# Reordering a fused attention and expert kernel: residual rows ahead of value shifts, a second product one unit later, weights in order of first use, separate buffers for the last group

## The chip, the core and the metric

The kernel runs on one core of one Trainium2 chip. The core has TensorE (PE, matmul; its weight loads are listed as PEld), VectorE (DVE), ScalarE (ACT), GpSimd (POOL) and SyncE (SP), each with an instruction stream of its own; streams meet at semaphores. Transfers are issued by SP, ACT or POOL and run on 16 DMA engines. The metric is the device time of one execution in microseconds (us), the median of the runs shown.

## What is computed

The input `x` has 8 sequences of 1024 tokens with 256 channels, in float32. Layer one is attention over 40 fixed distances to earlier tokens, with 16 heads of 16 channels, and a dense product pair; layer two sends each token to 2 of 16 experts.

```
xn = LN(x); q, k, v = split(xn @ qkv_w + qkv_b)
scores[n, j] = q[n] . k[n - OFFSETS[j]] / 4 + pos_bias[j];  -inf where n < OFFSETS[j]
out[n] = sum_j softmax_j(scores)[n, j] * v[n - OFFSETS[j]]   # OFFSETS: 0..32, 48, 64, 96, 128, 192, 256, 384
h = x + (out * sigmoid(xn @ gate_w + gate_b)) @ out_w + out_b
a = h + gelu(LN(h) @ fc1_w + fc1_b) @ fc2_w + fc2_b
y = LN(x + a)
p = softmax(y @ Wr + br); take the 2 largest experts, weights scaled to sum 1
e_k = gelu(LN(y @ W1 + b1) * g1 + be1) @ W2 + b2            # of the chosen experts
return LN(y + sum_k weight_k * e_k)
```

## The kernel before

The 8192 tokens are 64 tiles of 128. The **token phase** takes 4 tiles (a group) at a time in 16 passes (`one(i)` of each engine, i from 0 to 15), then an **expert phase** works through blocks of rows sorted by expert, and a **combine phase** adds the two expert rows and normalises. The change lies in the token phase.

Each engine's order of work is written out by hand; nothing reorders it. Pass i does the attention of group i, and, one pass later, the dense products of group i - 1 (`fed(i)`, i at least 1) and, two passes later, the routing of group i - 2 (`routing(i)`, i at least 2): choosing experts, counting places, and scattering the rows of `y` to their places in memory.

A pass has 8 units n of half a tile's heads. In unit n, PE writes the scores (`scores`, L549) into two banks, transposes the probabilities of unit n - 1 (`turn`, L558) and multiplies them with the values (`weigh`, L572); DVE adds the bias and takes the minimum (`biased`, L1147); ACT takes exponentials (L794) and copies the transposed tiles (`turned`, L801). Distances over 64 go another way: POOL multiplies queries and shifted keys (`products`, L960), PE sums them (`far_sums`, `far_turn`), ACT takes the exponential (`far_exponent`, L812), and POOL adds up the far values (`far_values`, L985 and L988) and makes the gate (`gate`, L967) when DVE has the denominators (`denominator`, L1164 and L1167). DVE then makes the output (`output`, L1172 and L1177), which PE transposes (`out_turn`) and projects (`out_proj`).

Between these, PE's three `lin` banks are used in turn in the order of the list `BODY`: first products (`f1`), second products (`f2`, `second_product`, L599, one per tile), the counts of routing (`count`, L622 to L626), the turned input of the next group (`input_turn`, `xT`) and its queries, keys and values. A bank is free when its reader is done; for `f2` that is DVE's `both_residuals` (L1202).

What the change touches:

- **Residual rows.** In each pass SP issues the next group's input, then the shifts of the values of tiles 2 and 3 (`shift_values`, L365, four transfers per tile, each tile waiting for its values), then the residual rows `x_res` (L435). POOL adds the bias to these (L1016) ahead of `far_values(i, 0)`.
- **The scatter.** POOL's `scatter(i - 2)` (L1001, 8 indirect transfers) stands behind `far_values(i, 1)`. `third_apply` (L1088), which normalises the next group's rows into the same buffer `y`, waits until it has landed:

```
dve.wait_ge(S["y_stored"][u], PRIMED + n * 16)
if not (isinstance(n, int) and n == 0):
    dve.wait_ge(S["yT_ready"], PRIMED + n * 2)
    dve.wait_ge(S["scattered"], n * (32 * NT))
norm_apply(2, y[:, u, 0:D], xx[:, u], u, "y_ready")
```

- **DVE in the last unit.** `third_apply` of tiles 0 and 1 stands at the end of unit 6; then `both_residuals` of tile 3 and the last `biased`; behind these the denominators and output of tile 2, the statistics, and `first_turned` (L1099), which copies the turned input out of the bank for PE's next queries (L489).
- **The start.** SP loads the input tiles, all constants and weights (20 loads on one semaphore, `w_loaded`), waits for them, stores the band of position biases to memory (L403, one transfer) and loads it back shifted into the tables `near` and `near0` (L409, four transfers). PE, ACT, POOL and DVE wait for all 20 loads, DVE also for the tables, ahead of its first statistics (L1082).
- **The end.** Behind the passes POOL scatters group 14, makes the reciprocal roots of group 15 (`norm`), clears `tail_rows` (L1057) and scatters group 15. DVE normalises group 15's four tiles (L1088), PE turns them, DVE routes them, PE counts (L622 to L626).

## Time and profile before

| | us |
|---|---|
| median of three runs | 2196.63 |
| lowest, highest | 2187.42, 2197.35 |
| the profiled execution's own time | 2196.83 |
| its span in the profile | 2194.9 |
| busy: PE | 1841.1 (84%) |
| busy: POOL | 1381.8 (63%) |
| busy: DVE | 1277.9 (58%) |
| busy: ACT | 1053.1 (48%) |
| first instruction of the first pass's scores on DVE | 76.42 |
| PE's first product in the expert phase | 1778.46 |

The span is cut into stretches that have different limits, so the busy shares are only averages. The time outside the span is 1.9 us. A matmul's end is modelled, so a busy PE is not a PE at its peak; where the granted clock is given as a mean of a stretch, 1.00 is 2.4 GHz and 0.50 is 1.2 GHz.

### The profile page before, as it was taken

What the parts mean: (1) busy time and instruction counts of PE and PEld (TensorE: products, weight loads), DVE (VectorE), ACT (ScalarE), POOL (GpSimd) and SP (SyncE); (2) the same over time, 40 slices, a digit from 0 to 9 for tenths busy, and PEclk for the clock granted to TensorE, in tenths of its full rate; (3) what the DMA queues carried; (4) which work ended last, traced back from release to release, by engine and by line L of the source; (5) the groups of instructions that cost most, each with busy time, mean ns of one, the idle gap of its engine ahead of it and who ended that gap; (6) DMA issues with size and microseconds to landing.
All of it is one profiled execution on the core that took longest, in us unless ns stands there. A gap on an engine that the chain in (4) does not pass through costs nothing. (4 is left out here: it accounts for less than half of the span.)

```text
span 2194.9 us, 49601 instructions
## 1 busy us (share of the span) xinstructions
PE 1841.1 (84%) x15623; PEld 1312.5 (60%) x15623; DVE 1277.9 (58%) x4915; ACT 1053.1 (48%) x2721; POOL 1381.8 (63%) x1930
## 2 busy tenths in 40 slices
PE   0789998989989998989998989999898659999920
PEld 0456574747565666656575747566665448888810
DVE  0454655556555565655656556555555347777768
ACT  0445454544545454545454544545453135555547
POOL 2475666748485857575766748485756236666678
PEclk9878999998989898988999988989897779999965
DMA  6111111111111111111111111111114454454468
GB/s 142 44 40 31 42 48 44 51 48 60 48 49 43 49 50 52 41 61 34 59 50 42 51 47 61 48 49 43 49 34 134 155 141 153 151 155 152 131 211 275
DMA packets 155089, 173.91 MB, mean 79 GB/s; under 512 B 24784, under 2 KB 143312, under 8 KB 154576
## 3 DMA queue, kind: packets, MB, share of 16 engines
q1 hardware_dynamic: 132176, 125.56, 19.5%
q0 software_dynamic: 13056, 35.73, 4.4%
q10 hardware_dynamic: 9600, 9.44, 1.3%
q8 instruction: 131, 2.15, 0.4%
q14 instruction: 126, 1.03, 0.2%
HBM read 80.05 MB, written 57.49 MB: 63 GB/s over the span
## 5 line engine op out<-in xcount | busy, mean ns | idle before, releaser
L1147 DVE CUSTOM_DVE_ANT_0 region<-s_ps,region,negmf 128x128 f32<-128x128 f32 x1024 | 288.0, 346 | 172.4 <-PE s_ps L549 166.0
L801 ACT COPY region<-t_ps 128x512 f32<-128x512 f32 x256 | 148.4, 580 | 397.5 <-PE t_ps L558 389.9
L794 ACT ACTIVATE region<-region,negm 128x128 f32<-128x128 f32 x1024 | 325.6, 393 | 23.6 <-DVE negm L1147 22.7
L489 PE MATMUL lin<-xn2T,w_f 128*128 128x512 f32 x512 | 235.7, 613 | 18.5 <-ACTq L759 18.5
L599 PE MATMUL lin<-w_f,tail_rows 128*128 128x256 f32 x1024 | 247.0, 397 | 0.0
L1016 POOL TENSOR_TENSOR x_res<-x_res,b_out 128x256 f32<-128x256 f32 x64 | 44.7, 726 | 315.5 <-DMA x_res<-in_L_attn_x 315.3
L960 POOL TENSOR_TENSOR region<-region 128x256 f32<-128x256 f32 x320 | 225.4, 737 | 14.2 <-ACT region L770 14.2
L572 PEld LDWEIGHTS o_ps<-region 128*64 128x64 f32 x4096 | 152.2, 148 | 130.3 <-ACT region L801 73.6
L572 PE MATMUL o_ps<-region 128*64 128x17 f32 x4096 | 176.8, 220 | 61.8 <-ACT region L801 51.6
L599 PEld LDWEIGHTS lin<-w_f,tail_rows 128*128 128x128 f32 x1024 | 196.7, 197 | 27.6
L988 POOL TENSOR_TENSOR facc<-facc,fprod 128x256 f32<-128x256 f32 x256 | 185.8, 726 | 20.1
L558 PE MATMUL t_ps<-cst,region 128*128 128x128 f32 x1024 | 176.2, 307 | 16.2 <-ACT region L794 16.2
L1001 POOL DMA_INDIRECT slot_rows<-y,slot_at x128 | 128.3, 1002 | 80.6 <-issue 44.0
L489 PE MATMUL lin<-region,w_in 128*128 128x512 f32 x256 | 155.5, 752 | 26.6 <-DVEq L1103 26.6
L489 PEld LDWEIGHTS lin<-xn2T,w_f 128*128 128x128 f32 x512 | 96.0, 195 | 133.6 <-issue 111.3
L1649 POOL DMA_INDIRECT expert_rows<-eeo,eindex x144 | 146.2, 1015 | 38.3 <-issue 33.7
L1629 ACT ACTIVATE egT<-eb_ps,gb_cols 128x128 f32<-128x128 f32 x288 | 116.2, 453 | 107.0 <-PE eb_ps L1593 107.0
L985 POOL TENSOR_TENSOR fprod<-region,pfar 128x256 f32<-128x256 f32 x256 | 164.8, 644 | 0.0
L558 PEld LDWEIGHTS t_ps<-cst,region 128*128 128x128 f32 x1024 | 122.7, 153 | 63.9 <-ACT region L794 34.3
L549 PE MATMUL s_ps<-region 32*64 32x128 f32 x4096 | 157.0, 295 | 0.3 <-DVE negm L1147 0.3
L849 ACT ACTIVATE tail_rows<-lin,col 128x512 f32<-128x512 f32 x128 | 88.0, 687 | 143.9 <-PE lin L489 143.9
L1583 PE MATMUL eh_ps<-region,xeT 128*128 x576 | 150.3, 384 | 0.0
(162 smaller groups left out, 3596.1 us busy)
## 6 DMA issues: line engine op xcount, KB each, us to landing
xe<-slot_rows SPq DMA_DIRECT2D x144, 128.5 KB, 2.1
crows<-expert_rows SPq DMA_DIRECT2D x32, 512.0 KB, 5.3
region<-region SPq DMA_DIRECT2D x143, 68.0 KB, 2.0
region<-in_L_attn_x SPq DMA_DIRECT2D x64, 128.0 KB, 2.3
x_res<-in_L_attn_x SPq DMA_DIRECT2D x64, 128.0 KB, 2.3
y_rows<-y SPq DMA_DIRECT2D x64, 128.0 KB, 1.7
region<-in_L_ffn_W SPq DMA_DIRECT2D x8, 1024.0 KB, 11.8
held<-y_rows SPq DMA_DIRECT2D x64, 128.0 KB
```

What stands on the lines that cost most here:

```text
L489: mm = pe.matmul(lin_bank(i, name, n)[:, 0:cols], l, r, start=(c == 0), stop=(c == len(lhs) - 1))
L549: mm = pe.matmul(s_ps[j][b * HALF:b * HALF + HALF, k * P:k * P + P], qm[row:row + ROW, e, c, q0:q0 + HALF], kT[row:row + ROW, c, k0:k0 + W ...
L558: mm = pe.transpose(t_ps[m % 2][:, k * P:k * P + P], prob[:, m % RINGS, k], ident)
L572: mm = pe.matmul(o_ps[b * HALF:b * HALF + HALF, at:at + VD], pT[:, r, k, b * HALF:b * HALF + HALF], vb[:, at:at + VD], start=True, stop=True)
L599: mm = pe.matmul(lin_bank(i, "f2", u)[:, 0:D], hT[:, m, u * P:u * P + P], w_f2[:, m], start=(m == 0), stop=(m == FF_TILES - 1))
L794: ins = act.activation(prob[:, r, k], sbias[:, r, k], ACT.Exp, bias=negm[:, u % 2, h:h + 1], scale=-1.0)
L801: act.copy(pT[:, m % RINGS].rearrange("p k q -> p (k q)"), t_ps[m % 2][:]).then_inc(S["pT_ready"], 1)
L960: ins = pool.tensor_tensor(prod[:, t % 2, k], qf[:, :, t * P:t * P + P], kT[:, :, at:at + P], ALU.mult)
L985: pool.tensor_tensor(heads(out), vd, wd, ALU.mult).then_inc(S["fstep"], 1)
L988: pool.tensor_tensor(facc[:], facc[:], fprod[:, j % 2], ALU.add).then_inc(S["fstep"], 1)
L1147: dve.tensor_tensor_reduce(sbias[:, r, k], s_ps[m % 2][:, k * P:k * P + P], bias[:, h], 1.0, negmf[:, u % 2, h:h + 1], ALU.add, ALU.min, n ...
L1583: mm = pe.matmul(h_ps[q][:, 0:HID], xeT[:, q, c], of(w1, e)[:, :, c].rearrange("p o h -> p (o h)"), start=(c == 0), stop=(c == KC - 1))
```

## The change

SP issues the residual rows of a pass ahead of the value shifts of tiles 2 and 3. PE's second product of tile 1 moves from unit 3 to unit 4, with its place in `BODY`; DVE's `both_residuals` and `third_stats` of tile 1 move to unit 5, and in unit 7 both halves of `first_turned` come ahead of the output and the statistics. The weights are loaded in the order of first use: nine loads on `w_loaded`, ten on `later_loaded` behind the bias tables, and the constants on `c_loaded`; the tables no longer hold DVE's statistics, and POOL's first `norm` comes ahead of its wait for weights. Of `near0` only the half that is not made by the corner mask is loaded. The rows `y` of group 15, their copies and their places get buffers of their own (`rows_of`; in the room of `w_in`), so `third_apply` of that group waits neither for the scatter nor for the store. The counts come from 5 matmuls instead of 8.

```diff
-BODY += [("vg", 2), ("vg", 3), ("f2", 0), ("count", 0), ("fs", 2), ("f2", 1), ("far", 2), ("oT", 0), ("ap", 0), ("fs", 3)]
+BODY += [("vg", 2), ("vg", 3), ("f2", 0), ("count", 0), ("fs", 2), ("far", 2), ("oT", 0), ("f2", 1), ("ap", 0), ("fs", 3)]
...
+    def rows_of(n):
+
+        return (y_last, y2_last) if n == ITER - 1 else (y, y2)
...
-    W_LOADS = 20
+    W_LOADS, LATER_LOADS = 9, 10
...
-        load(cst[:], a["consts"])
-        load(w_in[:, :, 0:3 * D], a["L0_attn_qkv_w"].rearrange("(c p) n -> p c n", p=P))
-        load(w_in[:, :, 3 * D:4 * D], a["L0_attn_gate_w"].rearrange("(c p) n -> p c n", p=P))
+        sp.dma_start(cst[:], a["consts"]).then_inc(S["c_loaded"], 16)
         load(g1c, a["L0_attn_ln1_g"].rearrange("(c p) -> p c", p=P))
...
+        sp.wait_ge(S["band_ready"], 3)
+        sp.dma_start(rep_dram, band[:].unsqueeze(1).to_broadcast([H, HALF, WIN + HALF])).then_inc(S["rep_stored"], 16)
...
+        for b in range(2):
+            sp.dma_start(near[b * HALF:b * HALF + HALF], shifted).then_inc(S["near_loaded"], 16)
+        for b in range(2):
+            sp.dma_start(near0[b * HALF:b * HALF + HALF, :, CORNER:WIN], shifted[:, :, CORNER:WIN]).then_inc(S["near_loaded"], 16)
+        load(b_out[:], bcast(a["L0_attn_out_b"]), "later_loaded")
+        load(w_out[:], a["L0_attn_out_w"].rearrange("(c p) n -> p c n", p=P), "later_loaded")
...
-            shift_values(i, (2, 3))
             for u in range(NT):
 
                 if fed(i):
                     sp.wait_ge(S["xx_ready"], (i - 1) * NT + (u + 1))
                 sp.dma_start(x_res[:, u], x_dram[bass.ds(i * NT + u, 1)].rearrange("o p d -> (o p) d")
                              ).then_inc(S["xr_loaded"][u], 16)
+            shift_values(i, (2, 3))
...
-            pe.matmul(bank[:, 0:NT * E], cst[:, C_TRI:C_TRI + P], flat, start=True, stop=False)
-            for d in range(1, NT):
-                pe.matmul(bank[:, d * E:NT * E], ones[:], flat[:, 0:(NT - d) * E], start=False, stop=(d == NT - 1))
-            for u in range(NT):
-                mm = pe.matmul(bank[:, NT * E:(NT + 1) * E], ones[:], both[:, u], start=(u == 0), stop=(u == NT - 1))
+            pe.matmul(bank[:, 0:(NT + 1) * E], cst[:, C_TRI:C_TRI + P], flat, start=True, stop=False)
+            for d in range(1, NT + 1):
+                mm = pe.matmul(bank[:, d * E:(NT + 1) * E], ones[:], flat[:, 0:(NT + 1 - d) * E], start=False, stop=(d == NT))
...
-                if n in (2, 3) and fed(i):
-                    second_product(i, i - 1, n - 2)
+                if n in (2, 4) and fed(i):
+                    second_product(i, i - 1, n // 2 - 1)
...
+        norm(0, 0, 0, NT, "mv1_ready", "eps1", "rstd1")
+        pool.wait_ge(S["c_loaded"], 16)
         pool.wait_ge(S["w_loaded"], 16 * W_LOADS)
...
         products(0, 0)
+        pool.wait_ge(S["near_loaded"], 64)
+        corner_mask(slice(0, 1))
         products(0, 1)
+        pool.wait_ge(S["later_loaded"], 16 * LATER_LOADS)
...
-        dve.wait_ge(S["w_loaded"], 16 * W_LOADS)
-        dve.wait_ge(S["near_loaded"], 64)
-
         def norm_stats(k, i, src, stats, out_ready, u):
...
-            dve.wait_ge(S["y_stored"][u], PRIMED + n * 16)
-            if not (isinstance(n, int) and n == 0):
+            if n < ITER - 1:
+                dve.wait_ge(S["y_stored"][u], PRIMED + n * 16)
                 dve.wait_ge(S["yT_ready"], PRIMED + n * 2)
+            if 0 < n < ITER - 1:
                 dve.wait_ge(S["scattered"], n * (32 * NT))
-            norm_apply(2, y[:, u, 0:D], xx[:, u], u, "y_ready")
+            norm_apply(2, rows_of(n)[0][:, u, 0:D], xx[:, u], u, "y_ready")
...
+        dve.wait_ge(S["w_loaded"], 16 * W_LOADS)
         for j in range(2):
             first_turned(PRO, j)
...
-                if n in (3, 4) and fed(i):
-                    both_residuals(i, i - 1, n - 3)
+                if n in (3, 5) and fed(i):
+                    both_residuals(i, i - 1, n // 2 - 1)
...
                 if n == 7:
+                    if more(i):
+                        first_turned(i, 0)
                     denominator(i, 2)
                     far_shifted(i, 3)
+                    if more(i):
+                        first_turned(i, 1)
+                    output(i, 2)
                     if fed(i):
                         third_stats(i, i - 1, 3)
-                    output(i, 2)
-                    if more(i):
-                        first_turned(i, 0)
                     second_stats(i, 1)
-            if more(i):
-                first_turned(i, 1)
             denominator(i, NT - 1)
```

PE, from the sums of tile 2's far distances in unit 3 to the scores of unit 5, in pass 2, before (`tail_rows` is also the room of the first products' result, so L599 is a second product; L572 is `weigh`, L549 the scores, L482 the output's turn):

```order
L558 MATMUL t_ps<-cst,region 128x128 x4
L572 MATMUL o_ps<-region 64x17 x8
L599 MATMUL lin<-w_f,tail_rows 128x256 x8
L572 MATMUL o_ps<-region 64x17 x8
L532 MATMUL lin<-cst,fs 128x80
L549 MATMUL s_ps<-region 64x128 x16
L558 MATMUL t_ps<-cst,region 128x128 x4
L482 MATMUL lin<-cst,og 128x128 x2
L558 MATMUL t_ps<-cst,region 128x128 x4
L572 MATMUL o_ps<-region 64x17 x16
L489 MATMUL lin<-w_out,oT 128x256 x2
L549 MATMUL s_ps<-region 64x128 x16
```

The same place of the changed kernel (L606 is the second product there, L579 `weigh`, L556 the scores):

```order
L565 MATMUL t_ps<-cst,region 128x128 x4
L579 MATMUL o_ps<-region 64x17 x16
L539 MATMUL lin<-cst,fs 128x80
L556 MATMUL s_ps<-region 64x128 x16
L565 MATMUL t_ps<-cst,region 128x128 x4
L489 MATMUL lin<-cst,og 128x128 x2
L565 MATMUL t_ps<-cst,region 128x128 x4
L579 MATMUL o_ps<-region 64x17 x8
L606 MATMUL lin<-w_f,tail_rows 128x256 x8
L579 MATMUL o_ps<-region 64x17 x8
L496 MATMUL lin<-w_out,oT 128x256 x2
L556 MATMUL s_ps<-region 64x128 x16
```

The second product left the place between the two groups of `weigh` in unit 3, ahead of the scores L549, and stands between those of unit 4, ahead of the projection L489 (L496).

DVE, behind the last `biased` of pass 2 (unit 7), before (L1161 to L1167 are the denominators, L1082 and L1085 statistics, L1172 and L1177 the output, L1099 `first_turned`):

```order
L1161 TENSOR_REDUCE dfar<-pfar 128x16
L1164 TENSOR_TENSOR dtot<-oc,dfar 128x16
L1167 RECIPROCAL rden<-dtot 128x16
L1155 TENSOR_TENSOR sfm<-sf,negm 128x80
L1082 BN_STATS bn<-xx 128x6
L1085 BN_AGGR mv<-bn 128x2
L1172 TENSOR_TENSOR osum<-oc,facc 128x256
L1177 TENSOR_TENSOR og<-osum,gden 128x256
L1099 TENSOR_SCALAR region<-lin,col 128x256 x2
L1082 BN_STATS bn<-x 128x6
L1085 BN_AGGR mv<-bn 128x2
L1099 TENSOR_SCALAR region<-lin,col 128x256 x2
```

The same place of the changed kernel (L1109 is `first_turned` there):

```order
L1109 TENSOR_SCALAR region<-lin,col 128x256 x2
L1171 TENSOR_REDUCE dfar<-pfar 128x16
L1174 TENSOR_TENSOR dtot<-oc,dfar 128x16
L1177 RECIPROCAL rden<-dtot 128x16
L1165 TENSOR_TENSOR sfm<-sf,negm 128x80
L1109 TENSOR_SCALAR region<-lin,col 128x256 x2
L1182 TENSOR_TENSOR osum<-oc,facc 128x256
L1187 TENSOR_TENSOR og<-osum,gden 128x256
L1092 BN_STATS bn<-xx 128x6
L1095 BN_AGGR mv<-bn 128x2
L1092 BN_STATS bn<-x 128x6
L1095 BN_AGGR mv<-bn 128x2
```

Both halves of `first_turned` moved ahead of the output and of both statistics; ahead of the second half stand only the denominators and one shift of far scores.

SP at the start, from the far biases to the shifted tables, before (`region<-band_rows` are the tables):

```order
L352 DMA farb<-in_pos_bias_rev 128x16x5
L352 DMA w_out<-in_L_attn_out_w 128x2x256
L352 DMA w_f<-in_L_attn_fc_w 128x2x1024
L352 DMA w_f<-in_L_attn_fc_w 128x8x256
L352 DMA w_r<-in_L_ffn_Wr 128x2x16
L399 DMA slot_rows<-cst 128x16x1
L403 DMA band_rows<-band 1024x1x192
L409 DMA region<-band_rows 64x16x128 x4
```

SP at the start of the changed kernel, from the constants to the tables:

```order
L384 DMA cst<-in_consts 128x716
L359 DMA col<-in_L_attn_ln_g 128x2x1
L359 DMA col<-in_L_attn_ln_b 128x2x1
L359 DMA w_in_room<-in_L_attn_qkv_w 128x2x768
L359 DMA col<-in_L_attn_qkv_b 128x2x1 x2
L391 DMA band_rows<-band 1024x1x192
L359 DMA farb<-in_pos_bias_rev 128x16x5
L359 DMA w_in_room<-in_L_attn_gate_w 128x2x256
L359 DMA b_vg<-in_L_attn_qkv_b 128x256
L359 DMA b_vg<-in_L_attn_gate_b 128x256
L401 DMA region<-band_rows 64x16x128 x2
L403 DMA region<-band_rows 64x16x64 x2
```

The band's store moved from behind all weights to the place behind the first norms, the query weights and their biases; the tables follow the nine first loads, and the weights of the later stages stand behind them.

## Rows read from the trace of the kernel before

**Rows 1.** The page, part 2: PE's granted clock in 40 slices, in tenths.

```profile
PEclk9878999998989898988999988989897779999965
```

**Rows 2.** Busy us by engine, PE's granted clock, DMA share in three stretches.

```profile
718.00:726.00 8.00, 7.50 (x77) 5.61 (x78) 5.65 (x28) 3.29 (x11) 7.36 (x11) 0.57 0.13 49
...
742.00:756.00 14.00, 10.75 (x89) 7.59 (x88) 11.18 (x39) 6.04 (x17) 12.80 (x20) 0.65 0.24 83
...
756.00:779.00 23.00, 21.13 (x124) 12.27 (x123) 14.19 (x48) 12.74 (x23) 14.53 (x23) 0.99 0.17 48
```

**Rows 3.** Timeline of PE: start, us, what ran [idle before <-releaser].

```profile
709.35 3.72 PE L599 MATMUL lin<-w_f,tail_rows 128*128 128x256 f32 x16
...
718.50 0.83 PE L572 MATMUL o_ps<-region 128*64 128x17 f32 x16 [1.70 <-ACT region L801]
...
721.27 1.99 PE L549 MATMUL s_ps<-region 32*64 32x128 f32 x32
...
752.01 3.78 PE L489 MATMUL lin<-region,w_in 128*128 128x512 f32 x4 [1.03 <-DVEq L1103]
```

**Rows 4.** The waits from 250 to 1600: us in total, times, longest.

```profile
POOL x_res L1016 <- DMA x_res<-in_L_attn_x: 259.2, 13, 21.2
...
DVE y L1088 <- DMA slot_rows<-y,slot_at: 58.6, 13, 6.0
...
PE lin L489 <- DVEq L1103: 23.2, 13, 2.9
```

**Rows 5.** Timelines of POOL, ACT and DVE in the pass from 700 us.

```profile
700.10 0.26 ACT L812 ACTIVATE pfar<-sfm 128x80 f32<-128x80 f32 x1
...
702.16 2.83 POOL L1016 TENSOR_TENSOR x_res<-x_res,b_out 128x256 f32<-128x256 f32 x4 [19.59 <-DMA x_res<-in_L_attn_x]
...
706.01 0.64 POOL L985 TENSOR_TENSOR facc<-region,pfar 128x256 f32<-128x256 f32 x1
...
708.72 0.25 DVE L1167 RECIPROCAL rden<-dtot 128x16 f32<-128x16 f32 x1
...
712.80 0.62 POOL L967 TENSOR_TENSOR gden<-eg,rden 128x256 f32<-128x256 f32 x1 [0.54 <-POOL facc L988]
...
738.05 0.96 POOL L1001 DMA_INDIRECT slot_rows<-y,slot_at  x1 [0.30 <-issue]
...
742.24 1.16 DVE L1088 TENSOR_SCALAR y<-xx,mv,rstd 128x256 f32<-128x256 f32 x2 [5.96 <-DMA slot_rows<-y,slot_at]
```

**Rows 6.** Timelines of SP, DVE, POOL and PE in the first 83 us.

```profile
37.77 4.81 SPq L409 DMA_DIRECT2D region<-band_rows  x4
...
51.31 0.43 DVE L1082 BATCH_NORM_STATS2 bn<-region 128x6 f32<-128x256 f32 x1 [48.02 <-DMA region<-band_rows]
...
57.63 1.00 DVE L1099 TENSOR_SCALAR region<-lin,col 128x256 f32<-128x256 f32 x2 [0.63 <-PE lin L498]
...
76.42 0.35 DVE L1147 CUSTOM_DVE_ANT_0 region<-s_ps,region,negmf 128x128 f32<-128x128 f32 x1 [0.45 <-PE s_ps L549]
...
51.40 1.89 POOL L942 TENSOR_TENSOR region<-region,cst 128x1024 f32<-128x1024 f32 x1 [19.59 <-DMA region<-band_rows]
...
82.96 0.65 PE L572 MATMUL o_ps<-region 128*64 128x17 f32 x16 [0.33 <-ACT region L801]
```

**Rows 7.** Transfers of the first 100 us; DMA share and GB/s of one stretch.

```profile
band_rows<-band SPq DMA_DIRECT2D x1, 768.0 KB, 10.6
...
19.00:23.00 4.00, 0.00 (x0) 0.00 (x0) 0.00 (x0) 0.00 (x0) 0.00 (x0) 1.00 0.95 335
```

**Rows 8.** Timeline of PE in the first pass, unit 4.

```profile
107.43 0.69 PE L482 MATMUL lin<-cst,og 128*128 128x128 f32 x2 [6.12 <-DVE og L1177]
```

**Rows 9.** Last group: normalisations (min/median/max ns), POOL's memset, counting matmuls.

```profile
L1088 DVE TENSOR_SCALAR y<-xx,mv,rstd x4: 396/406/3770, 1733.2 to 1737.6; 128x256 f32<-128x256 f32 x4
...
1733.66 3.53 POOL L1057 MEMSET tail_rows<- 128x4112 f32 x1
...
1751.31 1.87 PE L626 MATMUL lin<-both,ones 128*128 128x16 f32 x8
```

More of the change, by code:

```diff
@@ L275, in token_phase @@
     y2 = sb("y2", [P, NT, DW])
+    y_last, y2_last = (w_in_room[:, k * NT * DW:(k + 1) * NT * DW].rearrange("p (u d) -> p u d", u=NT) for k in range(2))
     yT = sb("yT", [P, KC, 2, P])
@@ L282, in token_phase @@
     one_hot = sb("one_hot", [P, 2, NT, E])
[L283 removed]
+    both = sb("both", [P, NT + 1, E])
     rwork2 = sb("rwork2", [P, 2, NT, E])
@@ L349, in _, with load @@
             sp.sem_inc(S["y_stored"][u], PRIMED)
-        def load(dst, src):
-            sp.dma_start(dst, src, allow_slow_non_contiguous=True).then_inc(S["w_loaded"], 16)
+        def load(dst, src, done="w_loaded"):
+            sp.dma_start(dst, src, allow_slow_non_contiguous=True).then_inc(S[done], 16)
         def load_tokens(j, u):
@@ L401, in _ @@
                      ).then_inc(S["xs_zeroed"], 16)
-        sp.wait_ge(S["band_ready"], 3)
-        sp.dma_start(rep_dram, band[:].unsqueeze(1).to_broadcast([H, HALF, WIN + HALF])).then_inc(S["rep_stored"], 16)
-        sp.wait_ge(S["rep_stored"], 16)
-        shifted = rep_dram.rearrange("h q x -> h (q x)")[:, HALF - 1:HALF - 1 + HALF * (WIN + HALF - 1)]
-        shifted = shifted.rearrange("h (q x) -> q h x", q=HALF)[:, :, 0:WIN]
-        for t in (near, near0):
-            for b in range(2):
-                sp.dma_start(t[b * HALF:b * HALF + HALF], shifted).then_inc(S["near_loaded"], 16)
         shift_values(0, (0, 1))
@@ L917, in _, with norm @@
             pool.sem_inc(S[name], PRIMED)
+        def norm(k, i, u0, u1, stats, done, ready):
+            pool.wait_ge(S[stats], i * NT + u1)
+            stand(pool, S["pool_held"])
+            pool.tensor_scalar(ve[k][:, u0:u1], mv[k][:, u0:u1, 1], EPS, None, ALU.add).then_inc(S[done], u1 - u0)
+            pool.wait_ge(S[done], i * NT + u1)
+            pool.tensor_tensor(rstd[k][:, u0:u1], ve[k][:, u0:u1], neghalf[:, u0:u1], ALU.pow).then_inc(S[ready], u1 - u0)
         pool.memset(kT[:, :, 0:HIST], 0.0).then_inc(S["hist_zero"], 1)
@@ L1278, in route_weights @@
                                    ALU.mult))
-            assert step(dve.tensor_tensor(both[:], one_hot[:, 0], one_hot[:, 1], ALU.add)) == BOTH_STEP
+            assert step(dve.tensor_tensor(both[:, 0:NT], one_hot[:, 0], one_hot[:, 1], ALU.add)) == BOTH_STEP
         def route_count(i, n, at=0):
@@ L1297, in route_place @@
             step(dve.tensor_reduce(slotf[:].rearrange("p u k -> p k u"), rwork2[:], AX.X, ALU.add))
-            if not (isinstance(n, int) and n == 0):
+            if 0 < n < ITER - 1:
                 dve.wait_ge(S["scattered"], n * (32 * NT))
-            for k, t in enumerate((y, y2)):
+            for k, t in enumerate(rows_of(n)):
                 at = C_DEST + k * TILES + n * NT
                 step(dve.tensor_copy(t[:, :, D], cst[:, at:at + NT]))
-            assert step(dve.tensor_copy(slot_at[:], slotf[:])) == SLOT_STEP
+            assert step(dve.tensor_copy((slot_at_last if n == ITER - 1 else slot_at)[:], slotf[:])) == SLOT_STEP
             tiles = slice(n * NT, n * NT + NT)
```

87 lines of the change are left out of this document (47 added, 40 removed).

## The prediction

> **What bounds the kernel now.** I read the page first. It shows that TensorE's (PE's) granted clock dips all through the passes [rows 1]. The page's chain of waits follows only the last 90 us, the combining at the end that this change leaves alone, so it can't price the edits. I therefore took the first 80 us, one pass of the sixteen (700 to 804 us) and the end of the token phase apart, with the waits and the timelines.
>
> In a pass PE is nearly full (7.50 of 8 us from 718 to 726 [rows 2]), and what it loses stands in two places. In unit 4 it waits 1.70 us for ScalarE's copy of a transposed tile, and runs the next stretch at a mean granted clock of 0.57; around the pass's end it waits again, and 742 to 756 us runs at 0.65 [rows 2, 3]. The two levels are 2.4 and 1.2 GHz, so part of each stretch was at half rate.
>
> Behind the end's waits stands a longer chain. GpSimd (POOL) sits idle for 259.2 us in 13 passes until the residual rows land [rows 4]; here from 682.6 to 702.16, though the exponentials that it needs next are there at 700.36 [rows 5]. It therefore finishes the far values of tile 0 late: the denominators are done at 708.97, its gate starts at 712.80. Everything on POOL up to the scatter follows without a pause, the last scatter is issued at 738.05, and VectorE (DVE), which must not overwrite `y` before the rows are out, stands until 742.24 [rows 5]: 58.6 us in 13 passes [rows 4]. DVE's later work is queued behind that, and PE waits for it before the next group's queries at 752.01 [rows 3], 23.2 us in 13 passes [rows 4].
>
> Before the first pass nothing runs until 51.31, when DVE's queue is let go by the bias tables [rows 6].
>
> **The change, part by part.** Times are of the profiled execution (2196.83 us, the median of three is 2196.63, so the sum holds for either).
>
> *Prologue.* Before, all weights, then the store of the band (10.6 us to land), then four table loads (37.77 to 51.31) stand in a row, and DVE's statistics, which need none of them, stand behind [rows 6, 7]. After, DVE waits only for the nine loads of first use before it moves the turned rows at L1099 (57.63 before). These lie with the band's store in one queue; the band, tenth in the queue, goes out near 6.4 (an estimate from the spacing of SP's issues), lands about 10.6 later at 17, and three loads of 0.5 MB lie behind it. I take 19.5. Bounds: 15, were the band no hindrance, and 27.2, when all twenty had landed before (the tables went out at 37.77, 10.6 behind the band, and the band behind the twenty). So this point moves by 57.6 - 19.5 = 38. The tables, issued at 17.5, need 13.5 as before, hence 31 to 33; DVE's first score step would come at 76.42 - 38 = 38.4, so they are hidden. If they came at 51 as before, the step would come near 53.7 and the gain would be 23. Not hidden is the corner mask (1.89 us [rows 6]), which now stands between two product groups on POOL. **36 us**, bounds 23 and 40.
>
> A rule speaks against this. The Trainium skill (DMA: Bandwidth & Descriptors, Queues, rings and completion order) says that on each DMA engine the descriptors of a queue are taken in ring order; so the first shifts of values would lie behind the ten later loads. The rows can price it alone: 2.6 MB at the 335 GB/s of 19 to 23 us [rows 7] are 8 us behind the tables, to about 41 to 45, against a first need near 45 (the first weighing, 82.96 before [rows 6], less 38). It costs 0 to 3 us, and pass 0's term has it.
>
> *Residual rows first (SP).* Four loads of 128 KB go ahead of eight shifts; both queues' issues stay the same in number. Their condition is a sum that POOL itself makes before it comes to them at 682.6 (702.16 less its 19.59 of waiting), so the rows have 18 us to land, and POOL adds them in time that it idles now. The far values start at 700.4 with the exponentials; their 6.25 us of work (706.01 to 712.26 now) end at 706.7, and the gate is then held by the denominators: 709.1 instead of 712.80, **3.7 us** here; over the passes 3.5. Behind it POOL's own work (29.4 us from the gate to DVE's step at 742.24) is unbroken, so the scatter and DVE's step move by the same amount [rows 5]. What is late next is POOL itself: the scatter stays the last to come.
>
> *Second product of tile 1 in unit 4 (PE).* Its 3.72 us at 709.35 leave unit 3 and stand where PE waited 1.70 [rows 3]. By hand: scores of unit 4 about 4 us earlier, at 709.7, output turn at 711.3 behind the gate's new time, product at 712.7 to 716.4, by when the copy is done; scores of unit 5 at 718.0 instead of 721.27, at full clock, and those of unit 6 about 5 earlier. But PE can't keep this: tile 3's second-product bank is freed by DVE behind the scatter wait, near 740.6, and PE, ready at 738.2, waits 2.4 us. So the edit alone is worth nothing where a scatter binds; it serves passes 0, 1 and 15.
>
> *DVE's order in the last unit.* Both turned halves come ahead of the outputs and statistics. PE's wait for them (1.03 in this pass, mean 1.8) goes; the last weighing then sets the queries, about 8.9 us behind DVE's step instead of 9.8 here and 10.5 with the mean wait: **1.6 us** a pass. Tile 3's statistics come later by 1 us, so POOL's far values of tile 3 end where they did; DVE reads them about 2 us later than that, so it stays hidden. The counting matmuls (16 to 10) shorten unit 3 and are inside the above.
>
> *Sum of a pass* (2 to 14): 3.5 + 1.6 = 5.1; 13 passes, **66 us**. From below: 3.5 if the order edit is worth nothing; from above 6.5, if the half-clock stretch [rows 2] shortens too.
>
> *Pass 0*: PE idles 6.12 us there for the output that waits for POOL [rows 8]; POOL now has its rows early: **6**, from 2 to 8. *Pass 1* has no scatter before it: unit 4's 3.3 (721.27 to 718.0) and the order's 1.6 are **5**. *Pass 15*: the gate's 3.5 and 1 more from unit 4, **4.5**.
>
> *End.* The new `y` buffers drop DVE's wait for the scatter, but the reciprocal roots stand behind the same scatter on POOL, so the first normalisation moves only from 1733.2 to 1732.7. That half microsecond matters: tile 1's took 3.77 us against a median of 0.41, beside POOL's memset from 1733.66 [rows 9]. Starting at 1733.1 it escapes, and PE's second turn comes 2.9 earlier. The count loses 6 of 16 matmuls at 0.23 (8 in 1.87 [rows 9]), 1.4. **4**, from 1.4 to 4.3.
>
> Total 36 + 6 + 5 + 66 + 4.5 + 4 = 121.5, so 2075 us. With all lower bounds about 2119, with all upper ones 2049.
>
> **Rivals.**
> 1. *The clock takes the pass's gain.* PE's waits move into one of 2.4 us and one of 1.2; a wait of 1.70 was followed by 8 us at 0.57 [rows 2, 3]. If the half-clock stretch at the end grows by 7 us, a pass loses 3.5 of its 5.1: 2121. For it: the longer wait. Against: unit 4's wait is gone, and before the end had as much idle in smaller pieces.
> 2. *Slower.* The same, but PE does not recover at all before the first products: then the 21 us of 756 to 779 take twice as long, a pass gains 5 and loses 21, 13 × 16 - 55 = 153 more: 2350. It decides from 17 us of added half clock a pass. Against: every stretch of dense products in the trace regains the full level (PEclk [rows 1]).
> 3. *The scatter doesn't move*, because its landing, 3.2 us behind the last issue, and not POOL's order sets it; then 13 × 1.6 = 21 stay of 66: 2120. Against: DVE's step follows POOL's last issue by about as much in the other passes too.
> 4. *Port meetings.* POOL's earlier work meets other DVE instructions, and one of the two stands still, as tile 1's normalisation did beside the memset [rows 9]. Such a meeting lasts as long as the other's instruction, 0.62 to 0.64 us for POOL's products [rows 5]; three on the path a pass are 2 us, 26 in all: 2101. Against: POOL and DVE overlap as much now. The Trainium skill (SBUF — State Buffer, Who interferes with whom) has it as a lock: VectorE in a two-port mode, or with two SBUF inputs against a GpSimd instruction that reads SBUF, and GpSimd take one port in turn, and who starts first holds it for the whole instruction; the memset's row agrees.
> 5. *More*: with full clock at the pass's end, 2049.
> 6. *No change*: the new waits for weights give the prologue's gain back and a pass stays as it is, 2190.
>
> **How the numbers follow.** Chances: forecast 0.60 (its own range 2049 to 2119), rival 1 0.13, rival 2 0.04, rival 3 0.09, rival 4 0.05, rival 5 0.06, rival 6 0.03. The range 2045 to 2130 leaves out rivals 2 and 6 and the tails of the rest, about 0.15. A measurement of this kernel tells about 0.5% (11 us) from no change: faster 0.93, same 0.03, slower 0.04.
>
> **What would show it.** Right: DVE's first L1099 step near 19.5 and first score step near 38; no wait of POOL for residual rows from pass 1 on; its gate of tile 0 within 0.3 us of DVE's reciprocal; no 1.70 us wait in unit 4; DVE's wait for the scatter still there and longer (near 7 us); no PE wait for turned rows before the queries; passes about 5 us shorter. Wrong: a half-clock stretch much longer than 14 us, a table load that DVE still waits for, or a gate held by something else than the denominators.

## The result, and the profile after

The changed kernel takes 2068.96 us (median of four, 2058.64 to 2071.93) where the kernel before takes 2194.08 (median of four): a ratio of 0.9419, 95% interval 0.9391 to 0.9448. 2075 was predicted. The profiled execution took 2071.93 us, its span is 2070.1 us, 124.8 less than before.

Cut at DVE's first score step of a pass (its first instruction on `s_ps` in that pass), the 124.8 us split like this. Each row is the difference of two start times in the two traces.

| stretch | before | after | gain | predicted |
|---|---|---|---|---|
| start to the first score step | 76.4 | 43.2 | 33.2 | 36 |
| pass 0 | 82.0 | 80.2 | 1.8 | 6 |
| pass 1 | 102.9 | 91.6 | 11.3 | 5 |
| passes 2 to 14 | 1335.9 | 1265.1 | 70.8 | 66 |
| pass 15 to the end | 597.7 | 590.1 | 7.6 | 8.5 |

**The clock.** The page's row of granted clocks answers to [rows 1]: the dips are fewer, not gone.

```profile
PEclk9799989899989899999989999999898599999965
```

**The start.** Timelines of SP, DVE, PE and POOL (start, us, what ran, idle before and its releaser), to be read beside [rows 6].

```profile
7.07 0.64 SPq L359 DMA_DIRECT2D farb<-in_pos_bias_rev  x1
7.75 8.69 SPq L359 DMA_DIRECT2D w_in_room<-in_L_attn_gate_w  x1
...
22.94 0.99 DVE L1109 TENSOR_SCALAR region<-lin,col 128x256 f32<-128x256 f32 x2 [13.54 <-DMA b_vg<-in_L_attn_gate_b]
...
43.22 0.35 DVE L1157 CUSTOM_DVE_ANT_0 region<-s_ps,region,negmf 128x128 f32<-128x128 f32 x1 [0.71 <-PE s_ps L556]
...
49.53 0.43 DVE L1092 BATCH_NORM_STATS2 bn<-region 128x6 f32<-128x256 f32 x1 [4.05 <-DMA region<-in_L_attn_x]
...
39.85 1.89 POOL L960 TENSOR_TENSOR region<-region,cst 128x1024 f32<-128x1024 f32 x1
...
41.68 1.10 PE L556 MATMUL s_ps<-region 32*64 32x128 f32 x32
...
45.22 1.92 PE L531 MATMUL lin<-region,cst 128*32 128x128 f32 x20 [2.43 <-POOL region L970]
```

DVE's first turned rows come at 22.94, not 19.5: they wait for the gate's biases, the last of the nine first loads. SP's issue of the gate weights, the second behind the band's store, took 8.69 us (0.43 to 0.70 for its neighbours), so the biases went out only behind it. The corner mask (39.85) does not hold the first score step: the scores that DVE waits for there start on PE at 41.68, ahead of the products that stand behind the mask. It is PE's next sums (45.22) that wait 2.43 us for those, so the mask costs in pass 0.

**A pass.** Timelines of POOL, DVE, ACT and PE in the pass that begins at 609.7 us, beside [rows 3, 5].

```profile
620.16 2.77 POOL L1029 TENSOR_TENSOR x_res<-x_res,b_out 128x256 f32<-128x256 f32 x4
...
639.78 0.64 POOL L995 TENSOR_TENSOR facc<-region,pfar 128x256 f32<-128x256 f32 x1 [15.90 <-issue]
...
647.82 0.25 DVE L1177 RECIPROCAL rden<-dtot 128x16 f32<-128x16 f32 x1
...
648.15 0.62 POOL L977 TENSOR_TENSOR gden<-eg,rden 128x256 f32<-128x256 f32 x1 [2.13 <-DVE rden L1177]
...
673.62 0.96 POOL L1011 DMA_INDIRECT slot_rows<-y,slot_at  x1 [0.30 <-issue]
...
676.34 1.23 DVE L1098 TENSOR_SCALAR y<-xx,mv,rstd 128x256 f32<-128x256 f32 x2 [6.09 <-DMA slot_rows<-y,slot_at]
...
683.20 0.27 ACT L821 ACTIVATE pfar<-sfm 128x80 f32<-128x80 f32 x1
683.37 0.58 ACT L810 COPY region<-t_ps 128x512 f32<-128x512 f32 x1
...
685.95 0.23 POOL L934 TENSOR_SCALAR ve<-mv 128x2 f32<-128x2 f32 x1 [2.04 <-DVE mv L1095]
...
694.54 0.62 POOL L977 TENSOR_TENSOR gden<-eg,rden 128x256 f32<-128x256 f32 x1 [0.24 <-POOL facc L998]
...
685.09 3.78 PE L496 MATMUL lin<-region,w_in_room 128*128 128x512 f32 x4
```

The residual rows are added at 620.16 with no wait, and the gate follows the reciprocal at 0.08 us (before: 3.6 as a mean). DVE still stands 6.09 us for the scatter, and PE goes into the queries at 685.09 without a wait. Two rows will matter below: ACT's copy at 683.37 stands right behind an exponential at 683.20 that needs POOL's far sum of tile 2, and POOL goes from its gate of tile 0 (648.15) to that of tile 3 (694.54) in 46.4 us, of which the 2.04 us at 685.95 are a wait.

Granted clock in unit 4's two stretches and around the pass's end (busy us by engine, clock, DMA share), beside [rows 2]:

```profile
644.00:652.00 8.00, 7.88 (x142) 6.67 (x135) 6.53 (x36) 5.16 (x15) 5.79 (x9) 1.00 0.01 3
652.00:660.00 8.00, 8.00 (x94) 6.36 (x95) 6.70 (x31) 4.05 (x14) 7.44 (x10) 1.00 0.14 51
676.00:690.00 14.00, 11.50 (x93) 8.46 (x92) 11.04 (x39) 6.83 (x18) 10.93 (x17) 0.64 0.24 84
```

Unit 4 runs at the full 2.4 GHz; only the end dips. Over 250 to 1500 us the waits (us in total, times, longest) name DVE's for the scatter, and neither POOL's for residual rows nor PE's for turned rows any more [rows 4]:

```profile
DVE y L1098 <- DMA slot_rows<-y,slot_at: 81.2, 13, 7.8
```

**The last group**, its normalisations and POOL's memset (min/median/max ns, first and last start), beside [rows 9]: tile 1 escapes the memset as foreseen, tile 2 runs into it and ends with it.

```profile
L1098 DVE TENSOR_SCALAR w_in_room<-xx,mv,rstd x4: 395/411/3581, 1611.8 to 1616.3; 128x256 f32<-128x256 f32 x4
...
L1070 POOL MEMSET tail_rows<- x1: 3527/3527/3527, 1612.7 to 1612.7; 128x4112 f32 x1
```

### The profile page after: what moved, and what is told of

Read it like the earlier page. It is cut to its first block and busy times, and to the rows that moved or that the text cites. A ratio compares the mean times of both kernels' runs of the same rounds, so it can differ in the third digit from the quotient of the medians.

```text
span 2070.1 us, 49430 instructions
## 1 busy us (share of the span) xinstructions
PE 1797.8 (87%) x15527; PEld 1282.7 (62%) x15527; DVE 1274.1 (62%) x4915; ACT 1056.0 (51%) x2721; POOL 1379.8 (67%) x1931
## 5 line engine op out<-in xcount | busy, mean ns | idle before, releaser
L496 PE MATMUL lin<-xn2T,w_f 128*128 128x512 f32 x512 | 238.2, 618 | 18.5 <-ACTq L768 18.5
L606 PE MATMUL lin<-w_f,tail_rows 128*128 128x256 f32 x1024 | 237.3, 385 | 0.0
L970 POOL TENSOR_TENSOR region<-region 128x256 f32<-128x256 f32 x320 | 228.5, 746 | 10.6 <-issue 10.5
L579 PEld LDWEIGHTS o_ps<-region 128*64 128x64 f32 x4096 | 156.3, 152 | 104.9 <-issue 55.7
L579 PE MATMUL o_ps<-region 128*64 128x17 f32 x4096 | 180.1, 222 | 36.0 <-ACT region L810 25.1
L606 PEld LDWEIGHTS lin<-w_f,tail_rows 128*128 128x128 f32 x1024 | 189.5, 190 | 25.0
L995 POOL TENSOR_TENSOR facc<-region,pfar 128x256 f32<-128x256 f32 x64 | 40.9, 638 | 241.8 <-issue 236.8
L565 PE MATMUL t_ps<-cst,region 128*128 128x128 f32 x1024 | 170.8, 302 | 16.2 <-ACT region L803 16.2
L496 PEld LDWEIGHTS lin<-xn2T,w_f 128*128 128x128 f32 x512 | 96.8, 196 | 135.5 <-issue 113.1
L496 PE MATMUL lin<-region,w_in_room 128*128 128x512 f32 x256 | 158.0, 763 | 14.5 <-DVEq L1113 14.5
L1011 POOL DMA_INDIRECT slot_rows<-y,slot_at x120 | 120.1, 1001 | 59.1 <-issue 42.0
L1620 PE MATMUL eo_ps<-region,egT 128*128 x576 | 148.7, 381 | 1.2 <-ACT egT L1646 0.9
```

Source lines behind the costliest of these rows:

```text
L496: mm = pe.matmul(lin_bank(i, name, n)[:, 0:cols], l, r, start=(c == 0), stop=(c == len(lhs) - 1))
L565: mm = pe.transpose(t_ps[m % 2][:, k * P:k * P + P], prob[:, m % RINGS, k], ident)
L579: mm = pe.matmul(o_ps[b * HALF:b * HALF + HALF, at:at + VD], pT[:, r, k, b * HALF:b * HALF + HALF], vb[:, at:at + VD], start=True, stop=True)
L606: mm = pe.matmul(lin_bank(i, "f2", u)[:, 0:D], hT[:, m, u * P:u * P + P], w_f2[:, m], start=(m == 0), stop=(m == FF_TILES - 1))
L970: ins = pool.tensor_tensor(prod[:, t % 2, k], qf[:, :, t * P:t * P + P], kT[:, :, at:at + P], ALU.mult)
L995: pool.tensor_tensor(heads(out), vd, wd, ALU.mult).then_inc(S["fstep"], 1)
```

## The experiments

Medians are of four executions; the ratio is to the kernel before on the same chip. The next columns are in us and from each run's one profile: start of the first score step, passes 2 to 14, the time at half clock in one of these passes (mean), and pass 15 to the end.

| kernel | median | ratio, 95% interval | first step | passes 2-14 | at half | end |
|---|---|---|---|---|---|---|
| before | 2194.1 | | 76.4 | 1335.9 | 17.3 | 597.7 |
| changed | 2069.0 | 0.9419 (0.9391, 0.9448) | 43.2 | 1265.1 | 13.4 | 590.1 |
| rows alone | 2149.5 | 0.9807 (0.9769, 0.9845) | 76.7 | 1300.4 | 13.1 | 593.0 |
| rows behind | 2134.5 | 0.9734 (0.9688, 0.9781) | 42.1 | 1315.1 | 16.0 | 596.4 |
| product back | 2076.3 | 0.9469 (0.9429, 0.9509) | 42.2 | 1264.2 | 8.9 | 594.3 |
| turns last | 2095.7 | 0.9558 (0.9523, 0.9592) | 43.3 | 1287.0 | 15.2 | 586.4 |
| two marks | 2054.0 | 0.9343 (0.9324, 0.9362) | 41.5 | 1258.0 | 12.1 | 581.2 |
| two rows | 2061.7 | 0.9380 (0.9362, 0.9398) | 42.0 | 1256.0 | 11.8 | 588.2 |
| band last | 2055.8 | 0.9373 (0.9340, 0.9407) | 35.1 | 1255.1 | 12.1 | 589.8 |
| roots first | 2055.2 | 0.9368 (0.9329, 0.9406) | 41.9 | 1253.2 | 11.6 | 582.0 |
| last shared | 2063.3 | 0.9388 (0.9357, 0.9419) | 43.4 | 1249.7 | 11.3 | 593.1 |
| roots between | 2057.6 | 0.9348 (0.9318, 0.9378) | 42.7 | 1246.4 | 7.6 | 590.3 |
| together | 2042.6 | 0.9288 (0.9259, 0.9316) | 35.5 | 1246.7 | 7.6 | 585.3 |
| exponent last | 2051.3 | 0.9343 (0.9314, 0.9373) | 34.6 | 1246.2 | 5.0 | 583.2 |

Four kernels have the same passes 2 to 14 (changed, band last, roots first, last shared): 1249.7 to 1265.1, mean 1255.8. So 13 passes are known to some 15 us, and less is no difference. The intervals of band last, roots first and last shared overlap the changed kernel's, so what these edits do is read from the stretches of their profiles.

**Rows alone**: the kernel before, with two statements exchanged.

```diff
-            shift_values(i, (2, 3))
             for u in range(NT):
...
                 sp.dma_start(x_res[:, u], x_dram[bass.ds(i * NT + u, 1)].rearrange("o p d -> (o p) d")
                              ).then_inc(S["xr_loaded"][u], 16)
+            shift_values(i, (2, 3))
```

> The kernel before with one edit: the residual rows' loads stand ahead of the value shifts. Theory (the chain from the rows over the gate to the scatter sets the end of a pass): the gate of tile 0 falls to within 0.3 us of the reciprocal, passes 2 to 14 lose 3 to 4 us each, in all about 46 us there and 2 to 6 in passes 0 and 1, so near 2145 against a profiled 2196.83; the 1.70 us wait in unit 4 and DVE's wait for the scatter stay. Rival (the clock): the gain needs the half-clock stretch of unit 4 to vanish, which this edit does not do, and the time stays above 2180.

Measured 2149.5: the chain holds, and the clock in unit 4 as the cause falls, since its dip stays (8.4 us a pass at half clock, 8.1 before). The gate stands 0.08 us behind the reciprocal, and 13 passes are 35.5 us shorter, 2.7 each and not the 3 to 4 expected; pass 0 is 72.8, 9.2 shorter. What is missing in a pass is lost on POOL: its gate of tile 1, which before had 1.75 us to spare behind DVE's reciprocal, now waits for it for 2.1 us, and the scatter's first issue starts 18.1 us behind the gate of tile 0 where it was 16.1 (means). DVE's waits for the scatter fell to 23.7 us, but PE's for turned rows stayed:

```profile
PE lin L489 <- DVEq L1103: 19.1, 13, 1.9
```

**Rows behind**: the changed kernel, with the same two statements exchanged back.

> The changed kernel with the residual rows' loads behind the value shifts again, all else as changed. Theory (chain): the gate stands 3.5 us behind the reciprocal again, passes 2 to 14 are 3.5 us longer each, 46 us, with passes 0, 1 and 15 some 10 more: about 2120 to 2125. Rival (the second product's place and DVE's order carry the pass): under 10 us lost, at most 2080.

Measured 2134.5, more than either theory gave: the 13 passes are 50 to 65 us longer than in the four kernels, 3.8 to 5.0 each, pass 1 6.1 (97.7), and POOL's wait is back:

```profile
POOL x_res L1029 <- DMA x_res<-in_L_attn_x: 269.0, 14, 22.2
```

**Product back**: tile 1's second product in unit 3.

```diff
-                if n in (2, 4) and fed(i):
-                    second_product(i, i - 1, n // 2 - 1)
+                if n in (2, 3) and fed(i):
+                    second_product(i, i - 1, n - 2)
```

> The changed kernel with tile 1's second product in unit 3 again (its bank order, residual and statistics with it). Theory (chain; PE waits at the end of the pass whatever it does in unit 4): a wait of 1 to 2 us returns in unit 4, but passes 2 to 14 change by less than 0.5 us each; pass 1 is 3 us longer, pass 15 about 1: 2070 to 2080. Rival (the clock): with the wait the half-clock stretch of unit 4, 8.1 us a pass before and none after, returns and costs about 4 us a pass: 2110 to 2125.

Measured 2076.3, its passes 1264.2, inside the four's spread, and pass 1 is 2.5 us longer (94.1). But two things changed inside the pass. POOL's gate of tile 1 waits for DVE's reciprocal again, as with the rows alone. The gates of tiles 0 and 1 in one pass of product back, then in one of the changed kernel:

```profile
642.87 0.62 POOL L977 TENSOR_TENSOR gden<-eg,rden 128x256 f32<-128x256 f32 x1 [2.12 <-DVE rden L1177]
...
659.90 0.62 POOL L977 TENSOR_TENSOR gden<-eg,rden 128x256 f32<-128x256 f32 x1 [1.92 <-DVE rden L1177]
```

```profile
648.15 0.62 POOL L977 TENSOR_TENSOR gden<-eg,rden 128x256 f32<-128x256 f32 x1 [2.13 <-DVE rden L1177]
...
663.47 0.75 POOL L977 TENSOR_TENSOR gden<-eg,rden 128x256 f32<-128x256 f32 x1 [0.24 <-POOL facc L998]
```

As a mean the scatter's first issue starts 18.2 us behind the gate of tile 0, not 16.2. And the half-clock time moved. In one pass of product back, PE's wait in unit 4 and the two stretches:

```profile
652.49 0.65 PE L579 MATMUL o_ps<-region 128*64 128x17 f32 x16 [2.35 <-ACT region L810]
...
652.00:662.00 10.00, 9.51 (x101) 7.11 (x102) 8.74 (x35) 5.25 (x17) 7.39 (x11) 0.66 0.01 2
672.00:690.00 18.00, 16.86 (x176) 12.14 (x176) 11.88 (x42) 10.17 (x24) 14.34 (x22) 1.00 0.19 66
```

The dip is back behind the wait in unit 4, and the one at the pass's end is gone in all 13 passes (as means 7.9 us and 0.0, against 0.0 and 12.1 in the changed kernel). With the end at full speed, the queries are 20.2 us ahead of the next first score step, not 22.8. The later scatter and the faster end about cancel. The rival had the dip in unit 4 right; that the total stays is no sign that a dip costs nothing.

**Turns last**: DVE's old order in unit 7.

```diff
                 if n == 7:
-                    if more(i):
-                        first_turned(i, 0)
                     denominator(i, 2)
                     far_shifted(i, 3)
-                    if more(i):
-                        first_turned(i, 1)
-                    output(i, 2)
                     if fed(i):
                         third_stats(i, i - 1, 3)
+                    output(i, 2)
+                    if more(i):
+                        first_turned(i, 0)
                     second_stats(i, 1)
+            if more(i):
+                first_turned(i, 1)
```

> The changed kernel with DVE's old order in unit 7 (the turned halves behind statistics and output). Theory: DVE's step on y to the next queries grows from 8.8 to 10.4 us, 1.6 us a pass, 14 passes: 2090 to 2094. Rival (the last weighing sets the queries anyway, or the longer wait only shifts idle time): no more than 5 us, under 2077.

Measured 2095.7: the order counts, 22 to 37 us over 13 passes (1.7 to 2.9 each). DVE's step to the queries is 11.0 us, and PE waits again:

```profile
PE lin L496 <- DVEq L1113: 27.7, 13, 2.5
```

**Two marks** and **two rows**: two ways to spare DVE the scatter, a second semaphore for tiles 2 and 3, or a second buffer (DVE then waits for the scatter one group back, ACT's copy for that of the pass).

```diff
-                dve.wait_ge(S["scattered"], n * (32 * NT))
+                dve.wait_ge(S["scattered" if u < NT // 2 else "scattered2"], n * (16 * NT))
```

```diff
-        return (y_last, y2_last) if n == ITER - 1 else (y, y2)
+        return (y_last, y2_last) if n == ITER - 1 else (y_odd if n % 2 else y, y2)
```

> The changed kernel with the scatter counted on two semaphores, one for tiles 0 and 1, one for tiles 2 and 3, so that DVE's first two normalisations wait for the first four of the eight transfers alone. Theory (the scatter's wait, 6.25 us a pass, binds passes 2 to 14): four issues of 1.27 us less to wait for, DVE's step 4 to 5 us earlier, a pass 4 to 5 us shorter, in all 50 to 65 us: 2005 to 2020. Rival (PE or the half-clock stretch at the pass's end binds next, the wait is only in front of it): a pass gains under 1.5 us, above 2050.

> The changed kernel with a second buffer for y, used by every other group, so that DVE's normalisation no longer waits for the scatter of the pass (ScalarE's copy of it into the one second buffer waits instead, late in the pass). Theory (the scatter binds): passes 2 to 14 fall from 97.3 to pass 1's 91.6, where no scatter stands, so 5.7 each, 74 us: about 1995. Rival (something else binds within 2 us of it): under 26 us, above 2040.

Both theories miss and both rivals hold: 2054.0 and 2061.7, with passes of 1258.0 and 1256.0 that are no shorter than the four's. What two marks gains lies at the end (581.2): there the second indirect transfer of group 14 came 2.09 us late and not 7.56, and the roots behind it let the first normalisation start 8.2 us earlier. In the passes DVE stands 5.5 us as a mean all the same, now for POOL's reciprocal roots, queued behind the scatter's issues (two marks):

```profile
669.08 1.06 DVE L1099 TENSOR_SCALAR y<-xx,mv,rstd 128x256 f32<-128x256 f32 x2 [5.53 <-POOL rstd L936]
```

**Band last**: the band's store behind the nine first loads.

> The changed kernel with the store of the band behind the nine first loads, not between them. Theory (the band's store held the last three first loads, in SP's issue and in the queue, and so the first turned rows: 22.94 us instead of the 15 that stand without it): first turned rows at 14 to 16, tables loaded near 36, the first score step at 36 to 38 instead of 43.2, a gain of 5 to 7 us: 2062 to 2064 on the profiled time. Rival (the weights take as long without the band): first turned rows not before 21, a gain under 2.

Measured 2055.8. DVE's first turned rows come at 14.68, so the band did hold them; the first score step at 35.12, 8.1 earlier. What it runs into next, in the timelines of DVE, PE and SP:

```profile
14.68 1.00 DVE L1109 TENSOR_SCALAR region<-lin,col 128x256 f32<-128x256 f32 x2 [5.31 <-DMA b_vg<-in_L_attn_gate_b]
...
51.50 0.43 DVE L1092 BATCH_NORM_STATS2 bn<-region 128x6 f32<-128x256 f32 x1 [14.12 <-DMA region<-in_L_attn_x]
...
38.40 1.92 PE L531 MATMUL lin<-region,cst 128*32 128x128 f32 x20 [5.43 <-POOL region L970]
...
38.54 9.74 SPq L372 DMA_DIRECT2D region<-region  x8
```

Unit 1 begins 2.1 us later than in the changed kernel (53.04 against 50.96), since DVE stands for the next group's rows, which SP issues behind ten later loads and eight value shifts. Pass 1 still begins 6.8 us earlier (116.6 against 123.4).

**Roots first** and **last shared**: the end. The first puts POOL's `norm` of group 15 ahead of `scatter(ITER - 2)`; the second gives the last group's rows back the shared buffers.

> The changed kernel with the reciprocal roots of the last group ahead of the scatter of group 14 on GpSimd. Theory (the last group's own buffers could not help because its roots stood behind that scatter, as the prediction said): the first normalisation of the last group 4 to 5 us earlier, the expert phase begins 3.5 to 5 us earlier, 2065 to 2068 on the profiled time. Rival (the scatter of group 14 then ends 1.5 us later or more and holds the last scatter): no gain.

> The changed kernel with the last group's y, its copy and its places in the shared buffers again, so that its normalisation waits for the scatter of group 14. Theory: the first normalisation of the last group moves by 0.5 to 3 us, as the scatter's landing stands 2.6 us behind its last issue and the roots only 2.2 us, so the time is within 4 us of the changed kernel. Rival (the own buffers are what brought the end's gain): the stretch from the last pass to the experts is 5 us longer or more.

The first gains more than expected (2055.2): counted from pass 15's first score step, the first normalisation comes 7.8 us earlier and PE's first expert product 7.5; 1.6 us of both are there already at POOL's gate of tile 0, ahead of where the edit acts. The scatter now lies behind, and with it the memset, so no tile meets it. The second costs 3.3 us to the experts, and tile 1 stands beside the memset again, as in [rows 9]. Roots first, then last shared:

```profile
L1098 DVE TENSOR_SCALAR w_in_room<-xx,mv,rstd x4: 401/412/471, 1590.9 to 1592.6; 128x256 f32<-128x256 f32 x4
...
1605.84 3.54 POOL L1070 MEMSET tail_rows<- 128x4112 f32 x1
```

```profile
L1098 DVE TENSOR_SCALAR y<-xx,mv,rstd x4: 396/407/3704, 1595.6 to 1599.8; 128x256 f32<-128x256 f32 x4
```

**Roots between**: two rows, and the roots between the scatter's halves.

```diff
             if routing(i):
-                scatter(i - 2)
+                scatter(i - 2, (0, 1))
             if fed(i):
                 norm(2, i - 1, 0, 2, "mv3_ready", "eps3", "rstd3")
+            if routing(i):
+                scatter(i - 2, (2, 3))
```

> The kernel with two buffers for y (as in the run of that name, where DVE still stood 5.5 us a pass, now for the reciprocal roots that GpSimd makes behind the scatter), and those roots of tiles 0 and 1 moved between the scatter's two halves. Theory (whatever is last on GpSimd ahead of DVE's step sets the pass: the scatter, then the roots): DVE's step comes 3 to 4 us earlier and a pass falls from 96.6 to 92 or 93 us, near the 91.6 of pass 1, which has no scatter; 45 to 60 us less than the two-buffer run: 2000 to 2017. Rival (PE's work, a part of it at half clock, is the bound behind it, and the wait only stands ahead of it): a pass gains under 1.5 us, 2045 or more.

DVE's step comes 5.8 us earlier behind the gate than in the changed kernel, its wait is 0.5 us, and yet the passes take 1246.4, 0.7 a pass under the four's mean: the size that the rival gave. ACT stands in DVE's place, behind POOL's far sum of tile 2:

```profile
675.46 0.27 ACT L822 ACTIVATE region<-region 128x80 f32<-128x80 f32 x1 [2.60 <-POOLq L1003]
...
676.26 1.04 PE L580 MATMUL o_ps<-region 128*64 128x17 f32 x16 [2.70 <-ACT region L811]
```

**Together**: roots between, band last and roots first in one.

> The run before this one with the two edits that gained by themselves: the band's store behind the nine first loads, the last group's roots ahead of the scatter of group 14. Theory (the three lie in different stretches): their gains add up, 7 us from the start and 8 from the end on top of the run before: 14 to 16 us under it. Rival (the end's gain is lost to the scatter of group 14, whose transfers run beside the experts' weights): under 10 us.

Measured 2042.6, 15.0 under roots between, as forecast in sum, and the fastest kernel of the study, 0.9288 of the one before. By the profiles 7.2 us come from the start and 5.0 from the end; another 4.5 in passes 0 and 1 were not in the forecast.

**Exponent last**: together, with ACT's far exponential of tile 3 behind its last copy.

```diff
-                if m in (4, 8, 12, 16):
+                if m in (4, 8, 12, 17):
```

> The run before this one (two buffers for y, roots between the scatter's halves, band last, last roots first) with one edit on ScalarE: the exponentials of tile 3's far distances, which wait for GpSimd's far sum of tile 2, stand behind the last copy of a transposed tile and no longer ahead of it. Theory (the pass hangs on GpSimd's order in two ways, over DVE's step on y and over this exponential, ahead of which ScalarE stood 2.60 us and PE then 2.70 for its copy; with both gone PE reaches the queries as soon as it has its own work done): DVE's step to the queries shrinks from 14.3 to about 11.8 us, a pass from 95.9 to 93 or 94, 25 to 35 us in all: 2007 to 2018. Rival (GpSimd's later work, far values of tile 3 and the products, or PE's own work at half clock, hold the next pass anyway): the queries come earlier but the next pass's first score step does not, under 0.7 us a pass: above 2033.

The rival holds: 2051.3, passes as long as in together (1246.2). The kernel is slower than together since pass 0 is 6.2 us longer and pass 1 3.2; why is open. PE reaches the queries earlier and then waits for DVE's outputs, which need POOL's gates:

```profile
674.53 0.44 PE L490 MATMUL lin<-cst,og 128*128 128x128 f32 x2 [0.94 <-DVE og L1192]
...
685.28 0.44 PE L490 MATMUL lin<-cst,og 128*128 128x128 f32 x2 [2.96 <-DVE og L1192]
...
637.94 0.62 POOL L980 TENSOR_TENSOR gden<-eg,rden 128x256 f32<-128x256 f32 x1 [1.82 <-DVE rden L1182]
...
683.93 0.75 POOL L980 TENSOR_TENSOR gden<-eg,rden 128x256 f32<-128x256 f32 x1 [0.24 <-POOL facc L1001]
```

## Why the prediction was right, and where it was not

The total came nearer than its terms. By the table of stretches the start, pass 0 and the end gave 7.9 us less than forecast, passes 1 to 14 gave 11.1 more. Part of the nearness is luck.

**Residual rows (3.5 us a pass).** Right: the gate fell from 3.6 to 0.08 us behind the reciprocal, 3.5 a pass. Alone the edit gave 2.7 a pass, taken out again it cost 3.8 to 5.0. The step that POOL's work behind the gate is unbroken holds only with tile 1's product moved as well; without that, POOL's gate of tile 1 waits 2.1 us.

**DVE's order (1.6).** Right in size: DVE's step to the queries fell from 10.5 to 8.8 us. Tile 3's statistics were not hidden, though: POOL waits 2.04 us for them (the row at 685.95), and its stretch from the gate of tile 0 to that of tile 3 grew from 44.6 to 46.4 us as a mean. The net is still 1.7 to 2.9 a pass.

**Tile 1's second product (nothing).** The total bears out the zero, the working does not. The prediction has the scatter come at the same time wherever the product stands; it comes 2.0 us later behind the gate with the product in unit 3 (product back), and a pass's end that is 2.5 us faster at full clock makes up for it. That the two cancel is luck.

**What holds a pass.** The prediction let the scatter's landing, through DVE's wait, set the end of the pass. It does end that wait in the changed kernel, but the roots are only 0.7 us ahead of it (DVE's step stands 28.3 us behind the gate, and 27.6 in two rows), so it is not the bound alone. Five kernels that spare DVE the scatter (two marks, two rows, and the three built on two rows) lie between 0.2 us over and 0.7 us under the four's mean in a pass. Whichever wait is taken away, the next one hangs on POOL too: DVE's step on the roots, ACT's copy on the far sum of tile 2, PE's output turn on the gates. POOL's stretch between the two gates is 45.9 to 46.6 us as a mean in all nine kernels that keep the rows first, DVE's new order and the product in unit 4, and none of the edits took work from it. In exponent last DVE's output of tile 3 follows that last gate by 0.10 us, where it followed by 2.7 in the changed kernel (means). A pass there is POOL's 46.0 us and 49.8 from the last gate to the next pass's first, in which PE waits 5.7 us, 2.9 of them for this output; PE is busy 88.0 of the 95.9. That POOL's stretch is one half of what bounds a pass is argued from these rows; a kernel with less work on POOL in that stretch was not tried. The sum came out since the rows moved the whole of POOL's chain. Rivals 3 and 4 fall: the scatter moved with the gate (its last issue ends 26.2 us behind it in [rows 5], 26.4 after), and the chain from the gate to DVE's step did not grow by port meetings (28.9 to 28.3 us).

**Rival 1, the clock.** Its sign was right at the end, where half-clock time grew from 8.7 to 12.1 us a pass, but unit 4's 8.1 us went away. Its price stays open: with 13.4, 8.9, 7.6 or 5.0 us at half clock a pass took 97.3, 97.2, 95.9 and 95.9, but no two of these kernels differ in the clock alone. Rivals 2, 5 and 6 did not come: only 0.8 us of half clock lie in the first 8 us of a pass, the end's dip did not vanish, and the start kept its gain.

**The start (36).** The step that failed is the first turned rows at 19.5: they came at 22.94, and at 14.68 with the band out of the way. The estimate let the three loads behind the band run right behind it; SP itself stood 8.69 us in one issue. The mask's 1.89 us, which the prediction takes off, did not fall into this stretch. Another 1.5 us went between the turned rows and the first score step: PE's 16 products took 10.18 us, not 8.88, as the first seven took 1.06 us or more each and the others 0.59 to 0.64, where before only the first four were slow. It looks like half clock, but the record of the granted clock begins only right behind the slow ones, at full speed. Before, PE had turned the input just ahead of the products; here it had been idle for 14.45 us.

**Pass 0 (6).** 1.8, and between 1.0 and -2.7 in the seven other kernels with this start and the rows first, but 9.2 for the rows alone. With the new start PE waits 2.43 us for POOL's products behind the mask and DVE 4.05 for the next rows, and 37.5 us of the pass run at half clock, against 34.1 before and 17.1 with the rows alone. Which of these costs how much is open. The Trainium skill's rule of ring order (DMA: Bandwidth & Descriptors, Queues, rings and completion order) was priced at the value shifts; PE has no wait for a shift here, and what came late was the next group's rows, which SP issues behind them.

**Pass 1 (5).** 11.3: its term left out the gate, which moved 4.0 us there too; rows behind gives 6.1 back, product back 2.5.

**The end (8.5 with pass 15).** 7.6. The roots did stand behind the scatter (roots first), and the buffers gave 3.3 us. The Trainium skill's lock on the shared port (SBUF — State Buffer, Who interferes with whom) agrees with tile 2's step here: 3.58 us beside the memset, 0.47 at most without.

## What to carry to other kernels

A long wait in front of a step does not say that the step sets the pace: before pricing a wait, ask what else hangs on the same engine, and expect its next consumer to stand where the first one stood. Before moving a chain earlier, look how much each of its later inputs has to spare (tile 1's reciprocal had 1.75 us, and the chain moved by 3.5). Price each edit in every stretch it touches, pass 1 and the queue's own issue times too. A total that stays the same can hide two changes that cancel.
